# Context keys of the first batch ahead of the last query chunk, sums of squares on ScalarE, weight loads in quarters

**Profile.** How to read it: one execution, slowest core, us unless ns; L and a number is a source line. 1 busy time by engine, 2 the same in 40 slices (tenths; PEclk the granted TensorE clock), 3 DMA queues, 4 the chain that set the end, 5 groups by cost and what they waited for, 6 DMA issues and landing times. The chain is left out here.

```text
span 870.9 us, 13003 instructions
## 1 busy us (share of the span) xinstructions
PE 841.3 (97%) x4356; PEld 708.3 (81%) x4356; DVE 614.9 (71%) x1241; ACT 477.9 (55%) x904; POOL 355.7 (41%) x423
## 2 busy tenths in 40 slices
PE   7999998899999999999999998999899999999998
PEld 5787786688888888888888887788799989999975
DVE  6559896577767666766767785644368599999955
ACT  4473342466666665666666676421241588888840
POOL 2276767535345253535344231000102365554333
PEclk9999999999999999999999999999999999999999
DMA  8325433611312222221210643653122434222426
GB/s 300 114 94 208 158 134 94 179 47 43 96 43 70 73 57 75 57 79 38 79 43 23 168 128 93 178 145 115 66 104 90 145 123 171 74 74 73 149 88 194
DMA packets 70530, 93.20 MB, mean 107 GB/s; under 512 B 30928, under 2 KB 46016, under 8 KB 68416
## 3 DMA queue, kind: packets, MB, share of 16 engines
q1 hardware_dynamic: 60608, 72.42, 26.5%
q0 software_dynamic: 8848, 18.11, 6.8%
q10 hardware_dynamic: 1008, 1.84, 0.6%
HBM read 102.63 MB, written 27.58 MB: 150 GB/s over the span
## 5 line engine op out<-in xcount | busy, mean ns | idle before, releaser
L892 POOL TENSOR_SCALAR probs<-probs,row_inv 112x487 f32<-112x487 f32 x128 | 86.7, 690 | 162.5 <-DVE row_inv L1023 162.5
L958 ACT ACTIVATE probs<-bank,neg_bias,rq 112x487 f32<-112x487 f32 x128 | 97.0, 758 | 65.5 <-DVE neg_bias L1039 65.3
L1030 DVE CUSTOM_DVE_ANT_0 bank<-bank,mask 112x487 f32<-112x487 f32 x128 | 85.2, 665 | 5.0 <-PE bank L216 4.3
L1013 DVE TENSOR_TENSOR p_t_lo<-bank,p_t_hi 125x448 fp32r<-125x448 f32 x128 | 79.0, 617 | 11.5 <-ACT p_t_hi L935 10.0
L935 ACT ACTIVATE p_t_hi<-bank 125x448 fp32r<-125x448 f32 x128 | 69.2, 541 | 19.8 <-PE bank L1118 19.8
L214 PE MATMUL bank<-wctx_hi,ctx_t_hi 128*125 128x512 f32 x192 | 78.2, 407 | 1.1 <-DVE k_tok L981 0.7
L1118 PEld LDWEIGHTS bank<-ident,probs 112*125 112x125 f32 x512 | 72.0, 188 | 5.3
L215 PE MATMUL bank<-wctx_lo,ctx_t_hi 128*125 128x512 f32 x192 | 76.0, 396 | 0.0
L216 PE MATMUL bank<-wctx_hi,ctx_t_lo 128*125 128x512 f32 x192 | 75.7, 394 | 0.0
L1118 PE MATMUL bank<-ident,probs 112*125 112x112 f32 x512 | 74.4, 271 | 0.0
L1894 DVE TENSOR_TENSOR expert_up_lo<-expert_raw,expert_up_hi 128x1408 fp32r<-128x1408 f32 x42 | 67.9, 1616 | 3.7 <-ACT expert_up_hi L1675 3.7
(11 more groups left out here) (260 smaller groups left out, 2271.2 us busy)
## 6 DMA issues: line engine op xcount, KB each, us to landing
wraw<-in_wqkv SPq DMA_DIRECT2D x7, 1024.0 KB, 5.3
q_roped<-q_out SPq DMA_DIRECT2D x28, 256.0 KB, 2.1
attn_t<-o_t SPq DMA_DIRECT2D x32, 224.0 KB, 3.0
q_tok<-q_roped SPq DMA_DIRECT2D x7, 896.0 KB, 5.7
ctx_raw<-in_ctxt SPq DMA_DIRECT2D x8, 750.0 KB, 4.7
expert_rows<-wo_raw SPq DMA_DIRECT2D x21, 256.0 KB, 2.0
shared_hidden<-attn_t SPq DMA_DIRECT2D x4, 1024.0 KB, 9.1
expert_raw<-attn_t SPq DMA_DIRECT2D x3, 1024.0 KB, 6.2
```

The source lines that it names most:

```text
L892: nc.gpsimd.tensor_scalar(p[:, 0:NKEY], p[:, 0:NKEY], ri[:, col:col + 1], 1.0, ALU.mult, ALU.mult).then_inc(normed, 1)
L958: nc.scalar.activation(Pm[(g % 2) * REP + h][:, 0:NKEY], sbank[h % 2][0:L, 0:NKEY], ACT.Exp, bias=nb[:, col:col + 1], scale=c["rq"][:, bas ...
L1013: nc.vector.tensor_tensor(pT[g % 2][1][:, :, h * L:(h + 1) * L], pbank[h % 2][0:CR, 0:NKT * L].rearrange("r (t l) -> r t l", t=NKT), f32(p ...
L1030: nc.vector.tensor_tensor_reduce(out=scores, in0=scores, in1=mask[:], scale=1.0, scalar=MASKED, op0=ALU.add, op1=ALU.max, accum_out=mx[:, ...
```

**Old kernel.**

| what | before |
|---|---|
| median of three executions | 874.95 us |
| the profiled execution | 872.71 us, span 870.9 us |
| TensorE busy (PE) | 841.3 us, 97% |
| VectorE busy (DVE) | 614.9 us, 71% |
| ScalarE busy (ACT) | 477.9 us, 55% |
| GpSimd busy (POOL) | 355.7 us, 41% |
| 124 to 141 us (last q chunk and the context behind it) | PE 17.00 of 17.00 us |
| 141 to 152 us (end of the block) | PE 7.48 of 11.00 us, clock 0.84 |
| 152 to 164 us (start of the first batch) | PE 10.07 of 12.00 us |
| 60 to 76 us (first q chunk) | PE 14.36 of 16.00 us |

**Reference program.**

```python
B, L, T, HIDDEN = 8, 112, 375, 512      # 896 tokens, 375 context rows for each of 8 batches
NUM_HEADS, NUM_KV_HEADS, HEAD_DIM = 16, 4, 128

def attention(x, h_ctx_kv, ...):         # x is layer-normed
    q = rms_norm((x @ wq).reshape(B, L, 16, 128), q_norm_w)
    k = rms_norm((x @ wk).reshape(B, L, 4, 128), k_norm_w)
    v = (x @ wv).reshape(B, L, 4, 128)
    k_ctx = rms_norm((h_ctx_kv @ wk_ctx).reshape(B, T, 4, 128), k_norm_w)
    v_ctx = (h_ctx_kv @ wv_ctx).reshape(B, T, 4, 128)
    q, k = (a * cos + rotate_half(a) * sin for a in (q, k))
    k_full = repeat(concatenate([k_ctx, k], 1), 4)
    v_full = repeat(concatenate([v_ctx, v], 1), 4)
    scores = einsum('blhd,bmhd->bhlm', q, k_full) / sqrt(128) + causal_mask
    return einsum('bhlm,bmhd->blhd', softmax(scores), v_full).reshape(B, L, 2048) @ wo

x = x + tanh(g_xattn) * attention(layernorm(x), ctx_2048, ...)
x = x + tanh(g_ffn) * moe(layernorm(x), ...)   # 8 experts, 2 of them for each token, and a shared one
```

**Change tried.**

- The context keys of the first batch are projected ahead of the last q chunk (into banks 4, 5, 6) and squared, summed and scaled between the tiles of that chunk. Two of the value tiles are projected behind it, the third between the second and the third score of the first batch. The context is loaded a chunk and a half earlier, in four pieces; the split of the context weights moves one chunk (keys) or two tiles (values) ahead.
- The sum of squares of a q tile is taken by ScalarE's accumulator, in four instructions of one head each; VectorE's reduction goes.
- Weights are loaded in quarters of 256 KB, one ahead of each of four stores; the third chunk's successor is split at the end of the k chunk, and the last two k tiles are scaled within the first q chunk.
- In the last chunk tiles 3 to 6 are added up by VectorE, not GpSimd.
- The mask, the first query rows, most of the query factors and the context of the second batch are loaded before the block ends; SyncE waits for the stores and clears semaphores behind the first loads of attention.
- In the attention block the first batch's four key pieces are transposed one behind the other.

```diff
@@ -61,7 +61,7 @@
     return i // 2 + (i % 2) * NEVEN
-FIRST_BANKS = (5, 6, 7, 4)
+FIRST_PIECES = {("k", 0): 4, ("k", 1): 5, ("k", 2): 6, ("v", 0): 7, ("v", 1): 3}
 W1, W2 = NH // NWO * DM, NH // NWO * DM + NH * 128
 WCTX = KT * 2 * KW * 4
 CTX_RAW, CTX_PART = -(-KT * T * 4 // 32) * 32, -(-KT * CR * 4 // 32) * 32
...
@@ -330,15 +338,35 @@
                     sp.wait_ge(q_r, i + 1 if i < NQ - 1 else NQ + 1)
                     sp.dma_start(scratch["rq"].rearrange("(t p) h -> p t h", p=128)[:, :, i * REP:(i + 1) * REP], rq[i % 2][:]).then_inc(rq_out[i], 16)
+                def load_factors():
+                    for i in range(NQ - 1):
+                        sp.wait_ge(rq_out[i], 16)
+                    first = slice(0, (NQ - 1) * REP)
+                    sp.dma_start(c["rq"][:].rearrange("l (b h) -> l b h", b=B)[:, :, first],
+                                 scratch["rq"].rearrange("(b l) h -> l b h", b=B)[:, :, first]).then_inc(tiles["rq_in"], 16)
+                    sp.dma_start(mask[:], io["c_mask"]).then_inc(tiles["mask_in"], 16)
                 def chunk(m, par, k, kind):
-                    sp.wait_ge(wlo, m + KT)
-                    load(m + 2, par)
-                    if m == 3:
-                        load_ctx(sp, io, tiles, 0)
+                    if m == NCH - 1:
+                        sp.wait_ge(rows_out[0], before(1, 0, 2) * 16)
+                        sp.dma_start(q_first[1][:], scratch["q"][0, at(0, L), :]).then_inc(tiles["q_first_in"], 16)
                     for t in range(NTT):
                         buf = (par + t) % 2
+                        if t == 0 and m < NCH - 1:
+                            sp.wait_ge(wlo, m + KT)
+                        if m < NCH - 1 and t < KT:
+                            load(m + 2, par, t)
+                        if m == NCH - 2 and t >= NTT - KT:
+                            if t == NTT - KT:
+                                sp.wait_ge(wlo, m + 1 + KT)
+                            load(NCH + 1, 1 - par, t - (NTT - KT))
+                        if m == 2 and t >= NTT - KT:
+                            load_context(t - (NTT - KT))
                         if kind == "q":
-                            sp.wait_ge(roped, (m - 1) * NTT + t + 1)
+                            if m == NCH - 1 and t >= LATE:
+                                sp.wait_ge(roped_late, t - LATE + 1)
+                            else:
+                                sp.wait_ge(roped, (m - 1) * NTT + t + 1)
                             dst, src = scratch["q"][at(m - 2, 1), t * 128:(t + 1) * 128, :], qo[buf]
                             dst = dst.rearrange("a l d -> (a l) d")
                         elif kind == "k":
@@ -350,9 +378,13 @@
                         sp.dma_start(dst, src[:].rearrange("l a d -> l (a d)")).then_inc(rows_out[buf], 16)
                         if m >= 3 and t == 2:
                             store_factors(m - 3)
+                        if m == NCH - 1 and t == 4:
+                            load_factors()
                 over_chunks(chunk)(sp)
+                sp.dma_start(tiles["k_tok"][0:L, NCT, :, :], scratch["k"][at(0, L), :].rearrange("l (h d) -> l h d", h=NKV)).then_inc(tiles["kself_in"], 16)
+                sp.wait_ge(tiles["ctx_los"], NCT)
+                load_ctx(sp, io, tiles, 1)
                 store_factors(NQ - 1)
-                sp.dma_start(tiles["k_tok"][0:L, NCT, :, :], scratch["k"][at(0, L), :].rearrange("l (h d) -> l h d", h=NKV)).then_inc(tiles["kself_in"], 16)
             @block.gpsimd
             def _(pool):
...
@@ -381,10 +413,20 @@
                     nc.gpsimd.tensor_tensor(rq[par][:, first:last, :].rearrange("l t h -> l (t h)"), ssr[:, first:last, :].rearrange("l t h -> l (t h)"),
                                             c["neghalf"][:, 0:(last - first) * 4], ALU.pow).then_inc(q_r, 1)
+                def context_norm(t):
+                    css, csr, crk = tiles["sums"]
+                    pool.wait_ge(tiles["csummed"], t + 1)
+                    if t:
+                        pool.wait_ge(tiles["cpowered"], t)
+                    pool.sem_inc(waited, 1)
+                    nc.gpsimd.tensor_scalar(csr[:], css[:, t, :], 1.0 / HD, EPS_RMS, ALU.mult, ALU.add).then_inc(tiles["cadded"], 1)
+                    pool.wait_ge(tiles["cadded"], t + 1)
+                    nc.gpsimd.tensor_tensor(crk[:, t, :], csr[:], c["neghalf"][0:CR, 0:NKV], ALU.pow).then_inc(tiles["cpowered"], 1)
                 def chunk(m, par, k, kind):
...
@@ -399,25 +441,18 @@
                             nc.gpsimd.tensor_scalar(ssk[:, t, :], ss[0][:, t, :], 1.0 / HD, EPS_RMS, ALU.mult, ALU.add).then_inc(k_ss, 1)
                             pool.wait_ge(k_ss, t + 1)
                             nc.gpsimd.tensor_tensor(rk[:, t, :], ssk[:, t, :], c["neghalf"][:, 0:4], ALU.pow).then_inc(k_r, 1)
-                        elif t == NTT - 1:
-                            factors(m, par, NSPLIT if m == NCH - 1 else 0, NTT)
-                        elif m == NCH - 1 and t == NSPLIT:
-                            factors(m, par, 0, NSPLIT)
+                        elif m < NCH - 1 and t == NTT - 1:
+                            factors(m, par, 0, NTT)
+                    if m == NCH - 1:
+                        for t in range(NCT):
+                            context_norm(t)
+                        factors(m, par, 0, SPLIT)
...
@@ -461,20 +496,31 @@
                         buf = (par + t) % 2
                         if m == 0 and 1 <= t < NTT - 1:
                             xt(t + 1)
-                        if t == (2 if m == 0 else 1):
+                        if m not in (2, NCH - 1) and t == (2 if m == 0 else 1):
                             weight(m + 1, 1 - par, k + par)
-                        if m == NCH - 1 and t == 3:
+                        if m == NCH - 2 and t == 3 or m == NCH - 1 and t == 1:
                             weight(m + 2, par, k + 1)
-                        if m == NCH - 2 and t >= NTT - NCT:
+                        if m == NCH - 1 and t < NCT:
+                            act.wait_ge(tiles["kproj"], t + 1)
+                            if t:
+                                act.wait_ge(tiles["csummed"], t)
+                            nc.scalar.activation(tiles["csq"][:], heads(early["k", t][0:CR, :]), ACT.Square).then_inc(tiles["csquared"], 1)
+                        if m == NCH - 3 and t >= NTT - NCT:
                             ctile = t - (NTT - NCT)
-                            act.wait_ge(tiles["ctx_in"], 16)
+                            act.wait_ge(tiles["ctx_in"], 16 * KT)
                             nc.scalar.activation(tiles["parts"][ctile][0][:], tiles["raw"][:, :, ctile * CR:(ctile + 1) * CR], ACT.Copy).then_inc(tiles["ctx_his"], 1)
                         act.wait_ge(proj, m * NTT + t + 1)
                         src = heads(cbank[t % NPB][:])
                         if kind == "q":
+                            if t == 0:
+                                act.wait_ge(sums_read, max(m - 2, 1))
+                                act.wait_ge(k_squared, 4 * NTT)
                             if not (m == 2 and t < 2):
-                                act.wait_ge(summed, (m - 2) * NTT + t - 1)
-                            nc.scalar.activation(sq[buf][:], src, ACT.Square).then_inc(squared, 1)
+                                act.wait_ge(summed, 4 * ((m - 2) * NTT + t - 1))
+                            for h in range(4):
+                                nc.scalar.activation(sq[buf][:, h, :], src[:, h, :], ACT.Square, accum_out=ss[par][:, t, h:h + 1]).then_inc(summed, 1)
+                            if m == 2 and t < 2:
+                                k_scale(NTT - 2 + t)
                         elif kind == "k":
                             if t >= 2:
                                 act.wait_ge(k_squared, 4 * (t - 1))
@@ -487,15 +533,9 @@
                                 act.wait_ge(rows_out[buf], before(k, par, t) * 16)
                             nc.scalar.activation(ko[buf][:], src, ACT.Copy).then_inc(v_fin, 1)
                     if kind == "k":
-                        k_scale(NTT - 2)
-                        k_scale(NTT - 1)
+                        weight(m + 2, par, k + 1)
                 over_chunks(chunk)(act)
-                for t in range(NCT):
-                    act.wait_ge(tiles["kproj"], t + 1)
-                    if t:
-                        act.wait_ge(tiles["csummed"], t)
-                    nc.scalar.activation(tiles["csq"][:], heads(early[t][0:CR, :]), ACT.Square).then_inc(tiles["csquared"], 1)
                 act.wait_ge(consts_in, 7 * 16)
                 nc.scalar.activation(c["tanhg"][:], c["gates"][:], ACT.Tanh).then_inc(tanh_s, 1)
...
-                        nc.vector.tensor_reduce(css[:, t, :], tiles["csq"][:], AX.X, ALU.add).then_inc(tiles["csummed"], 1)
-                        if t:
-                            scale(t - 1)
-                    scale(NCT - 1)
```

(159 more changed lines are left out.)

59 lines of the change are left out of this document (28 added, 31 removed).

**Effect.**

| | before | after |
|---|---|---|
| median | 874.8 us (873.11 to 875.63) | 889.32 us (888.57 to 889.76) |
| profiled execution, span | 872.71 us, 870.9 us | 889.28 us, 887.5 us |

A forecast was written before the change was run, and what follows sets the result against it. TensorE, 97% busy, was taken to set the time nearly everywhere, so only idle or slow stretches could be won back. 874.95 - 7.5 (removed) + 3.2 (added) = 870.6 us, range 867.4 to 873.7 us.

The forecast's parts named there:

- the price of the context key weights: Last but one chunk: weights loaded in quarters between stores, then split on ScalarE and VectorE; TensorE waits about 0.5 us.
- The strongest way to the other side: Last key-weight quarter lands late, TensorE waits some 4 us, falls to half clock; 877.8 us with longer key-piece wait; slower 0.08.
- The gain ahead of the barrier: End of the block: TensorE's 3.52 us standstill behind the last chunk goes, some 0.4 us still remains.
- its waits of 1.54 and 0.39 us: First batch: moved third value projection covers TensorE's 1.54 us; batch 1's context, coming early enough, removes 0.39 us.
- The 0.5 us counted at the start of the q chunks: Start of the q chunks: about 0.5 us won because the split of weights leaves the rotations' way.
- The idle time behind the key pieces: Ahead of the first score: four key pieces no longer separated by projections leave TensorE 2.3 us idle.
- The place of the values: First batch: third context value projection, moved between second and third scores, covers TensorE's wait of 1.54 us.
- The forecast that the sums of squares on ScalarE buy nothing: In the chunks: VectorE's shorter work gains no time, since TensorE is full there.

**Why the prediction was wrong.**

The forecast was 870.6 us (867.4 to 873.7), faster; measured were 889.32 us, slower by 14.5 us. The step that failed first and most is the price of the context key weights: 0.5 us of waiting in the sum, 8.59 us in the trace.

**The cause of most of the loss: a load behind stores.** The prediction said that the context key weights, loaded in quarters between the stores of the last but one chunk, would cost TensorE "about 0.5 us of waiting" ahead of the context keys. It waited 8.59 us, and then ran its next eight matmuls at half clock. The step reckoned with the split (1.9 and 2.3 to 3.0 us), but not with what stands ahead of the last quarter in SyncE's program: three stores and the store of the factors, each of which waits for GpSimd. With the four quarters issued ahead of the first store, and nothing else changed, the kernel took 878.96 us: 10.4 of the 14.5 us. Part of that could have been read from the trace of before, here SyncE's queue in the same chunk:

```profile
105.06 3.73 SPq L350 DMA_DIRECT2D q_roped<-q_out  x3
108.84 0.43 SPq L331 DMA_DIRECT2D q_factors<-rq  x1
```

The chunk's first three stores went out from 105.06 to 108.8 us and the store of the factors behind them, so the last quarter could not go out before 109.3 us. With the 4.5 us to landing and 4.3 us for the split that the trace after shows, TensorE, which ended that chunk at about 114.6 us, would have waited some 3.5 us (an estimate from these rows).

**The rest of the 8.59 us: the stores themselves came later.** The first store of the chunk went out at 110.42 us instead of 105.06 us. GpSimd's sums waited up to 2.75 us for older stores to land, now that loads stand between the stores in the same queue (at most 1.03 us before), and twice its power took 6.53 to 6.55 us instead of 4.82 us. That these two make up the whole 5.4 us is read from the timeline; no run took them away one by one. Late stores alone cost nothing: with the four quarters issued ahead of the stores the first store still went out at 110.65 us, and the keys' first matmul had no wait.

**The strongest way to the other side was the right one, and its size was wrong.** The prediction named it: the last quarter lands late, ScalarE and VectorE stand, TensorE waits ahead of the context keys and falls to half clock. It gave it 4 us and 877.8 us in all, and 0.08 to any slower time.

**The gain ahead of the barrier came nearly as forecast, that in the q chunks did not.** TensorE's 3.52 us of waiting at the end of the block became 0.74 us (0.4 were reckoned), and its waits of 1.54 and 0.39 us in the first batch went. The 0.5 us counted at the start of the q chunks are not in the trace: TensorE waited there for the rotations once before, 1.65 us, and three times after, 2.0 us in all, and ended the last but one chunk at 114.97 us instead of about 114.6 us.

**The idle time behind the key pieces had the right size and lacked its clock.** With the first batch's four key pieces evicted one behind the other, 2.3 us of idle TensorE were forecast ahead of the first score, and 2.23 us measured. But the granted clock was 0.65 in the two microseconds behind it, and eight spacings of 0.42 us instead of 0.23 us cost 1.5 us more. With the third value tile projected into that gap the time fell by 3.5 us (from 879.11 to 875.58 us).

**The place of the values was read as a gain and was a loss.** The prediction said that the third value projection between the second and third score covers the wait of 1.54 us. It did, but it overlooked that the evictions of all three value tiles had moved between the heads too. ScalarE's high part follows the exponent and VectorE's low part precedes the next mask, so the heads went one behind the other, and TensorE waited 4.09 us ahead of the second group. Turning that group's queries a head earlier did nothing (879.11 us with it, 878.96 us without, both with the key weights ahead of the stores). With that edit and the third value tile projected ahead of the first score, moving the evictions ahead of the heads took the time from 875.58 to 871.35 us. It took away a wait of 2.38 us; another, of 2.33 us, stayed, and a run that removed it by moving the next batch's first key projection back brought other waits and no time (871.97 us).

**A gain of the forecast size was there, once these were out of the way.** With the key weights issued ahead of the stores, the queries turned a head earlier, the third value tile ahead of the first score and the evictions ahead of the heads, the kernel took 871.35 us, ratio to before 0.9954 (0.9939 to 0.9968): 4.6 us less, where 4.3 us were forecast. That the two agree is in part luck: this kernel still has the wait of 2.33 us, which the forecast did not count, and lacks the idle time behind the key pieces, which it did. In the traces 2.5 us of the gain are there by the end of attention (last mask at 521.48 instead of 524.03 us); where the other 2 us lie is open, and the profiled execution of before was 2.1 us under its own median. The forecast that the sums of squares on ScalarE buy nothing was not tried by itself; VectorE's 14.0 us less of work shows nowhere as time.

**What to carry to other kernels.**

A load that is put between stores gets the deadline of the stores ahead of it in the queue's program: add up when those can go out (who fills their source, and what that engine does first), the time to landing and the split, and hold it against the time at which the operand is needed; cutting a load in quarters takes nothing off that, if the last quarter stands behind three stores. When work moves between the steps of a loop, follow its evictions on the other engines as well: moving the third value projection covered TensorE's wait here, and the evictions that moved with it, on ScalarE and VectorE, made the heads serial. And price an idle gap of TensorE with the half clock behind it, here 1.4 to 1.7 us (estimated from the spacing of the matmuls) for gaps of 2.23 to 8.59 us.

**What the runs showed of the hardware.**

GpSimd's power of 28 columns took 4.81 or 4.82 us three times in the kernel before and once after, but 6.53 and 6.55 us twice after. In both long ones VectorE's subtraction of two operands in SBUF had begun 0.44 to 0.45 us earlier, and in the traces of all six variants of the changed kernel the same two powers took 6.53 to 6.55 us. Here is the first, in the kernel after, and then one of before, in which GpSimd began first:

```profile
81.41 2.31 DVE L550 TENSOR_TENSOR w_lo<-wraw,w_hi 128x2048 fp32r<-128x2048 f32 x1
...
81.86 6.53 POOL L413 TENSOR_TENSOR rq<-q_ms,neghalf 128x28 f32<-128x28 f32 x1 [0.27 <-POOL q_ms L407]
...
83.64 0.68 DVE L645 TENSOR_TENSOR rope_a<-bank,cosw 128x512 f32<-128x512 f32 x1
```

```profile
98.96 4.82 POOL L381 TENSOR_TENSOR rq<-q_ms,neghalf 128x28 f32<-128x28 f32 x1 [0.26 <-POOL q_ms L375]
100.34 2.28 DVE L510 TENSOR_TENSOR w_lo<-wraw,w_hi 128x2048 fp32r<-128x2048 f32 x1
```

The 1.72 us more are what was left of VectorE's instruction (its next one starts at 83.64 us, 1.78 us behind the start of the power), so the power seems to wait for it; no run separated the two. The Trainium skill, page "SBUF — State Buffer", section "SBUF: two separate sides", says that VectorE and GpSimd take a shared pair of ports as an exclusive lock, that a VectorE operation with two inputs in SBUF takes it against a GpSimd operation that reads SBUF, and that the one that starts second is fully blocked. The first trace agrees. In the second GpSimd had begun 1.38 us earlier, and VectorE's 2.28 us inside the power show no blocking; there the measurement differs from the sentence, and it decides.
